# Reordering VectorE and ScalarE around tile 0 of a fused router, LoRA and FFN kernel

### Which function is being tuned?

```python
base = einsum('btd,od->bto', x, W)
logits = einsum('btd,ed->bte', x, Wr) + one_hot(language_ids, 8) * 5.0
topw, topi = top_k(logits, 2)
gates = sum(one_hot(topi, 8) * softmax(topw)[..., None], axis=-2)
h = einsum('btd,erd->bter', x, A)
lora = einsum('bter,bte,eor->bto', h, gates, B)
out = x + einsum('bsi,io->bso', base + 2.0 * lora, sign) * softplus(scale)
```

### What does the change do?

ScalarE rounds b before the two heads (A and Wr), and VectorE makes b's low part before theirs. In step 1, VectorE gates tile 0 first; b2's low part, which was made in step 0, and the transpose of x3 come behind h_gated. The wait for the language bias moves from b2's low part to the start of step 1.

```diff
 (ScalarE)
             high_x(0, 0, 0, first=True)
+            act.wait_ge(b_loaded, 16 * OC)
+            nc.scalar.activation(b_hi[:, :, :, :], b_in[:, :, :, :],
+                                 ACT.Copy).then_inc(b_hi_made, 1)
             act.wait_ge(head_turned, 1)
...
             nc.scalar.activation(wide_hi[:, :, 0:E], wrt[:, :, 0:E], ACT.Copy).then_inc(head_hi_made, 1)
-            act.wait_ge(b_loaded, 16 * OC)
-            nc.scalar.activation(b_hi[:, :, :, :], b_in[:, :, :, :],
-                                 ACT.Copy).then_inc(b_hi_made, 1)
 (VectorE)
             fold(0)
+            dve.wait_ge(b_hi_made, 1)
+            nc.vector.tensor_tensor(b_lo[:, :, :, :], b_in[:, :, :, :],
+                                    b_hi[:, :, :, :].bitcast(FP32), ALU.subtract).then_inc(b_lo_made, 1)
             dve.wait_ge(head_hi_made, 2)
...
-            dve.wait_ge(b_hi_made, 1)
-            nc.vector.tensor_tensor(b_lo[:, :, :, :], b_in[:, :, :, :],
-                                    b_hi[:, :, :, :].bitcast(FP32), ALU.subtract).then_inc(b_lo_made, 1)
             fold(1)
...
             def low_b2():
-                dve.wait_ge(bias_made, 1)
                 dve.wait_ge(b2_hi_made, 1)
...
             def step(q, r, s):
+                if s == 1:
+                    dve.wait_ge(bias_made, 1)
                 if has(s, -1):
...
-                if s == 0:
-                    turn_x(q, r, LEAD, first=True)
-                    low_b2()
-                elif has(s, LEAD):
+                if has(s, LEAD) and s != 1:
                     turn_x(q, r, LEAD, first=(s is not None and s + LEAD < S3))
...
                         .then_inc(h_gated_made, 1)
+                if s == 1:
+                    low_b2()
+                    turn_x(q, r, LEAD)
```

### Where does the old version spend its time?

The page is one execution under the profiler, slowest core; times in us unless marked ns, Lnnn a source line. Parts: engine busy times, 40 slices in busy tenths (PEclk is TensorE's granted clock), DMA queues, the critical chain, the costliest instruction groups (busy, mean ns, idle before and its releaser), DMA issues.

```text
span 162.8 us, 3711 instructions
## 1 busy us (share of the span) xinstructions
PE 158.3 (97%) x1070; PEld 153.8 (94%) x1070; DVE 97.6 (60%) x416; ACT 66.0 (41%) x177; POOL 52.1 (32%) x50
## 2 busy tenths in 40 slices
PE   7999998999999999999999999999999999999993
PEld 5788897999999999999999999999999999999992
DVE  5689997555556665554554555556665555455741
ACT  3654722434344333344444343344333344443440
POOL 2994453332222233333333322222333333333000
PEclk9999999999999999999999999999999999999998
DMA  4996323424333333334333333333333333111113
GB/s 170 380 146 136 90 82 101 131 70 146 105 122 114 124 119 115 124 129 129 129 129 127 104 101 117 112 121 123 113 123 120 128 129 129 64 64 64 68 66 129
DMA packets 29431, 19.51 MB, mean 120 GB/s; under 512 B 7248, under 2 KB 24432, under 8 KB 29424
## 3 DMA queue, kind: packets, MB, share of 16 engines
q1 hardware_dynamic: 28496, 18.23, 36.5%
q10 hardware_dynamic: 928, 1.20, 2.0%
HBM read 11.03 MB, written 8.39 MB: 119 GB/s over the span
## 4 chain that ended last, share of the span: by engine, by line
PE 90%; DVE 7%; issue 1%; ACT 0%; DVEq 0%
PE pair L643 66%; PE pair L679 14%; PE p_b L577 2%; PE p_ht L686 2%; PE pair L589 2%; DVE m_full L470 2%; PE pair L596 2%; PE pair L603 2%; DVE xt L432 1%; DVE wide_lo L476 1%; DVE gate L547 1%; DVE b_lo L501 0%; DVE b_lo L487 0%; DVE wide_lo L483 0%; ACT y L395 0%
## 5 line engine op out<-in xcount | busy, mean ns | idle before, releaser
L300 POOL TENSOR_TENSOR xt_lo<-xt,xt_hi 128x512 fp32r<-128x512 f32 x32 | 41.6, 1299 | 91.5 <-ACT xt_hi L348 91.5
L643 PE MATMUL pair<-wide_hi,xt_hi 128*128 128x392 f32 (+1 forms) x248 | 60.8, 321 | 0.0
L643 PE MATMUL pair<-wide_hi,xt_lo 128*128 128x392 f32 (+1 forms) x248 | 58.3, 311 | 0.0
L643 PE MATMUL pair<-wide_lo,xt_hi 128*128 128x392 f32 (+1 forms) x248 | 58.3, 311 | 0.0
L643 PEld LDWEIGHTS pair<-wide_hi,xt_lo 128*128 128x128 f32 x248 | 38.6, 188 | 0.0
L643 PEld LDWEIGHTS pair<-wide_lo,xt_hi 128*128 128x128 f32 x248 | 38.5, 188 | 0.0
L643 PEld LDWEIGHTS pair<-wide_hi,xt_hi 128*128 128x128 f32 x248 | 38.3, 189 | 0.1
L394 ACT ACTIVATE y<-pair 128x256 f32<-128x256 f32 x31 | 11.9, 384 | 44.3 <-PE pair L679 44.3
L516 DVE TENSOR_TENSOR logits<-pair,bias 128x8 f32<-128x8 f32 x32 | 5.3, 165 | 35.7 <-PE pair L643 35.7
L432 DVE STREAM_TRANSPOSE xt<-x_in 128x512 f32<-128x512 f32 x32 | 22.7, 710 | 3.7 <-DVE top L524 3.2
L348 ACT ACTIVATE xt_hi<-xt 128x512 fp32r<-128x512 f32 x32 | 20.3, 633 | 2.8 <-DVE xt L432 2.8
(11 more groups left out here) (82 smaller groups left out, 142.0 us busy)
## 6 DMA issues: line engine op xcount, KB each, us to landing
x_in<-in_x SPq DMA_DIRECT2D x128, 64.0 KB, 1.9
out<-y SPq DMA_DIRECT2D x31, 256.0 KB, 2.1
sign_in<-in_L_ffn_sign ACTq DMA_DIRECT2D x4, 256.0 KB, 5.1
w_in<-in_L_cond_W SPq DMA_DIRECT2D x4, 256.0 KB, 4.9
a_in<-in_L_cond_A SPq DMA_DIRECT2D x4, 64.0 KB, 5.1
b_in<-in_L_cond_B SPq DMA_DIRECT2D x4, 64.0 KB, 4.2
out<-y SPq DMA_DIRECT2D x1, 128.0 KB, 1.7
out<-y ACTq DMA_DIRECT2D x1, 128.0 KB, 1.8
```

The lines of the kernel that those rows point to most:

```text
L300: nc.gpsimd.tensor_tensor(xt_lo[n][:, :, :].rearrange("p j (g b) -> p g j b", g=NQ), xt[n][:, :, :, :], xt_hi[n][:, :, :].bitcast(FP32).re ...
L643: last = nc.tensor.matmul(pair[n][bank][:, at0:at0 + hi - lo], l[:, k, :], w[:, k, lo:hi], start=(opens and k == 0 and l is xt_hi[n] and w ...
```

### What were the times without the change?

| What | Value |
|---|---|
| Median of 3 runs | 164.6 us (164.39 to 165.2) |
| The profiled execution: its time | 164.64 us |
| The profiled execution: its span | 162.8 us |
| Mean granted TensorE clock, share of full speed | 0.997 |
| TensorE matmul busy | 158.3 us (97%) |
| VectorE busy | 97.6 us (60%) |
| ScalarE busy | 66.0 us (41%) |
| GpSimd busy | 52.1 us (32%) |
| Share of TensorE in the chain that ended last | 90% |
| Share of VectorE in that chain | 7% |
| Mean DMA traffic | 120 GB/s |

### What did the forecast say?

The prediction took TensorE, 97% busy, to bound the kernel. It summed -0.85 for the closed gap, +0.1 for the late low part and +0.05 for the slip to -0.7, giving 163.9 us, 163.4 to 164.7 in 8 of 10.

### What happened to the run time?

About level: a run takes 0.43% less time than it did.

| | Before | After |
|---|---|---|
| Median | 164.7 us (22 runs) | 164.13 us (22 runs) |
| Ratio after to before | | 0.9957, 95% interval 0.994 to 0.9975 |
| Span of the profiled execution | 162.8 us | 162.3 us |
| TensorE in the chain that ended last | 90% | 98% |
| VectorE in that chain | 7% | under 0.5% |

The kernel is faster by 0.43%, with an interval of 0.25% to 0.6%. Half a per cent lies inside that interval, so on which side of it the true value lies is not settled. The ratio is an estimate from all runs and not the quotient of the two medians: these alone are 0.57 us apart (0.9965), and 0.43% of 164.7 is 0.71 us.

What follows compares the result with a forecast made beforehand.

Steps and rivals of the forecast that it cites:

- The gap: TensorE's wait before the transpose of tile 0's gated values, 25.94 to 26.77; closing it should gain about 0.85 us.
- What delays h_gated: On VectorE: b2's low part and x3's transpose, 0.70 us each, and a gate that took 1.28 against 0.23 later.
- What is held: On VectorE, tile 0's gate at worst waits out GpSimd's earlier subtraction, until 24.6; h_gated ends at 25.1 to 25.4.
- The debt: Late low part of tile 0's transposed values makes TensorE wait 0 to 0.2 us; +0.1 taken into the total.
- b ahead of the heads: Rounding order in the prologue: removes no TensorE wait; VectorE's chain may slip 0 to 0.25 us, counted as +0.05.
- The way to the other side: GpSimd's x3 subtraction holds tile 1's chain, TensorE waits in tiles 2 and 3, about 1 us: 165.0; slower 0.08.
- The sum: Whole kernel: -0.85, +0.1 and +0.05 give -0.7 us, to 163.9 us; within 0.5% had chance 0.50.

### Why was the prediction right, and which terms were mis-sized?

The main cause of the measured outcome (0.43% faster, 164.13 against 164.7 us) is that GpSimd's subtraction for x3, 1.29 us long, no longer runs while VectorE computes tile 0's gate. Before, the gate stood at 1.28 us and ended 0.03 us after that subtraction; with the subtraction alone held back until after h_gated (tile 0's gated values), and VectorE's order untouched, the gate took 0.23 us and the kernel 163.81 against 164.79 us (ratio 0.9943, 0.9921 to 0.9965). The change reaches the same by moving x3's transpose, which sets the subtraction off.

- **The gap.** The forecast was that TensorE's one gap, in front of the transpose of tile 0's gated values, closes, for 0.85 us, and that the gain reaches the end. It closed for 0.83 us, and the 128.54 us from the transpose of tile 1's gated values to TensorE's last product are the same before and after. Right. The 0.85 was read off the gap itself, so it did not depend on which of the causes below held h_gated back.
- **What delays h_gated.** The forecast named both moved instructions, 0.70 us each, and the held gate. The runs separate them. x3's transpose alone moved closes the whole gap (ratio 0.9947); b2's low part alone moved brings 0.14 us in the trace and nothing measurable in time (0.9996), because the cast and the second expert's row then wait for GpSimd instead. Of the two, b2's move is not needed, and with the hold alone taken away neither is: counting b2's low part as a delay of 0.70 us was wrong by itself.
- **What is held.** The forecast let the gate wait out GpSimd's earlier subtraction, the one for x2, at worst. It was an instruction ahead of the gate that waited: the second expert's row took 1.10 instead of 0.29 us and ended within 0.02 us of that subtraction's end (24.75). h_gated ended at 25.49, 0.5 us before TensorE loaded for its transpose (26.00), so this hold cost nothing.
- **The debt.** The forecast let 0 to 0.2 us come back as a wait for the low part of tile 0's transposed values, and put 0.1 into the sum. It came to 0.16 us, or 0.19 against the kernel with x3's transpose alone moved: inside the bounds, but not by the forecast's own times, which had the low part ready by 27.9 at the latest and wanted at 27.85. With both instructions behind h_gated, x3's transpose ends at about 26.8, ScalarE rounds x3 before the transposed values of tile 0, and their low part was ready at 27.99. What the forecast left out is that TensorE wants it for the load of the weights, 0.12 us ahead of the product (before: load at 28.59, product at 28.71). The load was due at about 27.88 and came at 28.11, the product followed at 28.14 instead of 28.0, and the first pair took 0.31 instead of 0.24 us.
- **b ahead of the heads.** The forecast was no gain and a slip of 0.05 us on VectorE. In the trace after, from the start of the first fold of M to the second it is 1.97 us, as before: no slip. Rounding b ahead of A and Wr alone gave 0.9998 (0.9977 to 1.0018).
- **The way to the other side.** The forecast gave "slower" a chance because GpSimd's subtraction for x3 would hold tile 1's chain and make TensorE wait in tiles 2 and 3. The subtraction did come late, 27.51 to 28.80, but tile 1's cast came up only at 28.97 and took 0.17 us; what VectorE ran inside the subtraction (a transpose, the search for the largest values, the low part of tile 0's values) was not held, and TensorE lost nothing behind tile 1's transpose.
- **The sum.** Forecast -0.7 us, to 163.9. The traces give -0.67; 0.43% of 164.7 is 0.71. The median stands at 164.13, inside the range. The estimate of 0.43% lies within half a per cent, the outcome given the highest chance; the interval reaches past it.

The Trainium skill says in "SBUF — State Buffer", section "Who interferes with whom", that VectorE and GpSimd share a pair of ports as an exclusive lock: a VectorE instruction with two SBUF inputs, or a cast or tensor_scalar in a two-port mode, blocks until a GpSimd instruction that started first and reads SBUF is done. The traces agree in each case seen: the gate (inputs expert_no and second) at 1.28 us, the cast at 0.84, the second expert's row at 1.10 and 1.23, each ending with GpSimd's subtraction, where the same instructions take 0.23, 0.17 and 0.29 otherwise. In which mode the cast and the second expert's row ran, no row shows.

### What carries over to other kernels?

Before moving a late instruction, look at what runs on GpSimd beside it: a VectorE instruction of 8 elements per partition that shows the length of a GpSimd instruction and ends with it is being held, and reordering only its neighbours on VectorE may move the hold to the next instruction. Ask what each moved instruction sets off on other engines, and move the one that starts the holder, or delay the holder itself. Do not move more than that: what is put behind is owed in the next step, here 0.19 us by the traces for b2's low part. And when asking when TensorE wants an operand, go by the load of the weights and not by the product.

### What did the runs show of the hardware?

- Which VectorE instruction is held depends on what kind it is and on which comes up during the subtraction. In the kernel with x3's transpose alone moved it was the cast of two values per partition: 0.84 us. The search for the top two's positions (0.16 us), the transposes (0.71 us), the low part of the transposed gated values, which has one input in PSUM (0.29 us), and the addition of 1 to a single value per partition were not held: in the kernel after, that addition ran at 23.60 in 0.15 us inside a subtraction that began at 23.46, and the next instruction, on 8 values, was held to its end.
- The holding seems to work the other way too: GpSimd's subtraction for x1 starts while VectorE makes a low part of M and took 1.68 us in all six traces, where the later ones took 1.29. No run tested it by a change.
- TensorE's weight load for a low-rank product stands 0.12 us ahead of the product at its pace: 28.59 and 28.71 before, 28.48 and 28.60 with x3's transpose alone moved. In the one case behind a wait it stood 0.03 ahead (28.11 and 28.14), and the pair of products took 0.31 us from start to start instead of 0.24.
